# Pair sums of a CIN kernel as three passes on rounded parts

### Which function is being tuned?

```python
def _cin_layer(X0, Xi, W, b):
    H = W.shape[0]
    F0_, Fi = (X0.shape[1], Xi.shape[1])
    Wr = W.reshape(H, F0_, Fi)
    return jnp.einsum('hjk,bjd,bkd->bhd', Wr, X0, Xi) + b[None, :, None]
X0 = embedded_features
Xi = X0
res = []
for W, b in Ws:                      # three layers
    Xi = _cin_layer(X0, Xi, W, b)
    res.append(Xi.sum(axis=2))
return jnp.concatenate(res, axis=1)
```

### What was edited?

The pair sum becomes a `split_matmul` of three passes on rounded parts (type fp32r) of x2 and of the diagonal arrangement. x2 is rounded by ScalarE at chunk 6 of the next tile, and GpSimd subtracts to get the remainder behind its third addition of that tile. The step's x is rounded and its remainder taken in the same way, once per step at the first tile. The diagonal arrangement is then filled by 16 transfers from these on-chip parts, where before 8 came from device memory. `w0_a` and `w0_b` now share memory with `out1` and `out2`.

```diff
-PAIR_AT, SAVE_AT = 4, 6
+PAIR_AT, SAVE_AT, SPLIT_AT, XN_AT = 4, 6, 6, 4
...
-        diag = [sb(f"diag{p}", [P, TILES, TILE_B, JX]) for p in range(2)]
+        xn_h = sb("xn_h", [P, TILES, JX], F32R)
+        xn_l = sb("xn_l", [P, TILES, JX], F32R)
+        diag_h = [sb(f"diag_h{p}", [P, TILES, TILE_B, JX], F32R) for p in range(2)]
+        diag_l = [sb(f"diag_l{p}", [P, TILES, TILE_B, JX], F32R) for p in range(2)]
...
             def place_diag(g):
-                for b in range(TILE_B):
-                    rows = slice(b * EMB, (b + 1) * EMB)
-                    sp.dma_start(diag[g % 2][rows, :, b, :],
-                                 x_row[g * P + b * EMB:g * P + (b + 1) * EMB, :, :]).then_inc(s_diag[g % 2], 16)
+                sp.wait_ge(s_xnl, g + 1)
+                for diag, parts in ((diag_h, xn_h), (diag_l, xn_l)):
+                    for b in range(TILE_B):
+                        rows = slice(b * EMB, (b + 1) * EMB)
+                        sp.dma_start(diag[g % 2][rows, :, b, :].bitcast(F32),
+                                     parts[rows, :, :].bitcast(F32)).then_inc(s_diag[g % 2], 16)
...
-            sp.wait_ge(s_clear, 2)
-            place_diag(0)
             for g in range(NSTEPS):
...
                     load_xn(g + 1)
-                    if g > 0:
-
-                        sp.wait_ge(s_pair, TILES * g)
-                    place_diag(g + 1)
+                if g == 0:
+                    sp.wait_ge(s_clear, 4)
+                if g > 1:
+
+                    sp.wait_ge(s_pair, TILES * (g - 1))
+                place_diag(g)
...
-                pe.wait_ge(s_x2, tile + 1)
+                pe.wait_ge(s_x2l, tile + 1)
...
-                pe.matmul(pair_ps[:, :, :], x2[tile % 2][:, :], diag[par][:, t, :, :],
-                          start=True, stop=True).then_inc(s_pair, 1)
+                split_matmul(pair_ps[:, :, :], x2_h[tile % 2][:, :], x2_l[tile % 2][:, :],
+                             diag_h[par][:, t, :, :], diag_l[par][:, t, :, :], True, True).then_inc(s_pair, 1)
...
+            def round_xn(g):
+                if g > 0:
+
+                    act.wait_ge(s_diag[(g - 1) % 2], DIAG_LOADS * ((g - 1) // 2 + 1))
+                act.activation(xn_h[:, :, :], xn[g % 2][:, :, :], ACT.Copy).then_inc(s_xnh, 1)
+
+            def round_x2(tile):
+                act.wait_ge(s_x2, tile + 1)
+                if tile >= 2:
+                    act.wait_ge(s_pair, tile - 1)
+                act.activation(x2_h[tile % 2][:, :], x2[tile % 2][:, :], ACT.Copy).then_inc(s_x2h, 1)
...
+                    if c == XN_AT and t == 0:
+                        round_xn(g)
+                    if c == SPLIT_AT and tile >= 1:
+                        round_x2(tile - 1)
                     weigh(tile, c)
             save_pair(NTILES - 2)
+            round_x2(NTILES - 1)
             save_pair(NTILES - 1)
...
+            def low_x2(tile):
+                pool.wait_ge(s_x2h, tile + 1)
+                pool.tensor_tensor(x2_l[tile % 2][:, :], x2[tile % 2][:, :], x2_h[tile % 2][:, :].bitcast(F32),
+                                   ALU.subtract).then_inc(s_x2l, 1)
+
+            def low_xn(g):
+                pool.wait_ge(s_xnh, g + 1)
+                pool.tensor_tensor(xn_l[:, :, :], xn[g % 2][:, :, :], xn_h[:, :, :].bitcast(F32),
+                                   ALU.subtract).then_inc(s_xnl, 1)
...
                     add(whole, whole, prod[k][:, :, :], chained + k).then_inc(s_chain, 1)
+                    if k == 2 and tile >= 1:
+                        low_x2(tile - 1)
+                    if k == 2 and tile % TILES == 0:
+                        low_xn(tile // TILES)
...
                 if tile >= 2:
-                    pool.wait_ge(s_pair, tile - 1)
+
+                    pool.wait_ge(s_x2l, tile - 1)
...
+            low_x2(NTILES - 1)
```

More of the change, by code:

```diff
@@ L117, in cin_kernel @@
         x_ps = psum("x_ps", [P, STEP])
-        w0_a = sb("w0_a", [P, ZT, HID])
-        w0_b = sb("w0_b", [P, ZT, HID])
         w0_h = sb("w0_h", [P, ZT, HID], F32R)
@@ L143, in cin_kernel @@
         x2 = [sb(f"x2_{p}", [P, HID]) for p in range(2)]
+        x2_h = [sb(f"x2_h{p}", [P, HID], F32R) for p in range(2)]
+        x2_l = [sb(f"x2_l{p}", [P, HID], F32R) for p in range(2)]
         pair = sb("pair", [P, JX, GROUP_B])
@@ L148, in cin_kernel @@
         out2 = sb("out2", [P, BATCH])
+        w0_a = out1[:, 0:ZT * HID].rearrange("p (g m) -> p g m", m=HID)
+        w0_b = out2[:, 0:ZT * HID].rearrange("p (g m) -> p g m", m=HID)
         s_w0_in = sem("s_w0_in")
@@ L182, in cin_kernel @@
         s_x2 = sem("s_x2")
+        s_x2h = sem("s_x2h")
+        s_x2l = sem("s_x2l")
+        s_xnh = sem("s_xnh")
+        s_xnl = sem("s_xnl")
         s_pair = sem("s_pair")
@@ L195, in cin_kernel @@
         CHAIN = NA + 1
-        DIAG_LOADS = 16 * TILE_B
+        DIAG_LOADS = 16 * 2 * TILE_B
         FIRST_SLOTS = (0, 2, 5, XSLOTS)
@@ L561, in add @@
                 return pool.tensor_tensor(out_, in0, in1, ALU.add)
-            for par in range(2):
-                pool.memset(diag[par][:, :, :, :], 0.0).then_inc(s_clear, 1)
+            def low_x2(tile):
[6 more added lines that the diff above has]
+                                   ALU.subtract).then_inc(s_xnl, 1)
+            for diag in diag_h + diag_l:
+                pool.memset(diag[:, :, :, :].bitcast(F32), 0.0).then_inc(s_clear, 1)
             for q in range(CHUNKS):
```

### Where does the old version spend its time?

How to read it: one execution, slowest core, us unless ns; L and a number is a source line. 1 busy time by engine, 2 the same in 40 slices (tenths; PEclk the granted TensorE clock), 3 DMA queues, 4 the chain that set the end, 5 groups by cost and what they waited for, 6 DMA issues and landing times.

```text
span 1186.6 us, 20506 instructions
## 1 busy us (share of the span) xinstructions
PE 1159.3 (98%) x5328; PEld 954.7 (80%) x5328; DVE 1005.7 (85%) x2965; ACT 916.2 (77%) x2989; POOL 921.1 (78%) x912
## 2 busy tenths in 40 slices
PE   4999999999999999999999999999999999999996
PEld 2888888888888888888888888888888888888885
DVE  5999996999879997899969999699996999969972
ACT  4888885888768886788858888588885888868882
POOL 4888885888768887788867888588885888858883
PEclk9999999999999999999999999999999999999998
DMA  8322220122221122221122221122220222202001
GB/s 303 153 86 86 86 84 17 72 86 86 86 80 33 60 86 86 84 86 36 54 87 85 85 86 48 42 86 85 85 86 4 86 86 86 85 7 82 7 1 54
DMA packets 32837, 89.73 MB, mean 76 GB/s; under 512 B 22096, under 2 KB 26448, under 8 KB 28496
## 3 DMA queue, kind: packets, MB, share of 16 engines
q1 hardware_dynamic: 32000, 87.45, 20.5%
q10 hardware_dynamic: 720, 0.98, 0.3%
HBM read 86.84 MB, written 1.57 MB: 75 GB/s over the span
## 4 chain that ended last, share of the span: by engine, by line
PE 94%; POOL 3%; DMA 1%; DVE 1%; issue 1%; ACT 0%; POOLq 0%; ACTq 0%; DVEq 0%
PE y L261 23%; PE y L259 23%; PE y L260 23%; PE third L310 6%; PE third L299 6%; PE x_ps L259 4%; PE x_ps L261 4%; PE x_ps L260 4%; POOL acc_a L561 3%; DMA w_b<-w0b 1%; PE x_ps L272 1%; POOL x L561 0%; DVE z_l L455 0%; ACT z_h L350 0%; ACT prod L376 0%
## 5 line engine op out<-in xcount | busy, mean ns | idle before, releaser
L561 POOL TENSOR_TENSOR acc_a<-acc_a,prod 128x512 f32<-128x512 f32 x512 | 663.6, 1296 | 185.1 <-ACT prod L376 147.8
L376 ACT ACTIVATE prod<-y,xn 128x128 f32<-128x128 f32 x2048 | 585.9, 373 | 191.8 <-PE y L261 173.9
L486 DVE SCALAR_TENSOR_TENSOR acc_d<-y,xn,acc_d 128x128 f32<-128x128 f32 x2176 | 615.4, 342 | 75.7 <-PE y L261 72.3
L259 PE MATMUL y<-w_h,x_h 128*128 128x512 f32 (+1 forms) x1280 | 531.7, 415 | 1.7 <-DVE x_l L461 1.7
L261 PE MATMUL y<-w_h,x_l 128*128 128x512 f32 (+1 forms) x1280 | 498.0, 389 | 0.0
L260 PE MATMUL y<-w_l,x_h 128*128 128x512 f32 (+1 forms) x1280 | 497.6, 389 | 0.0
L260 PEld LDWEIGHTS y<-w_l,x_h 128*128 128x128 f32 x1280 | 241.9, 189 | 56.4
L259 PEld LDWEIGHTS y<-w_h,x_h 128*128 128x128 f32 x1280 | 241.4, 189 | 56.7 <-DVE x_l L461 2.0
L261 PEld LDWEIGHTS y<-w_h,x_l 128*128 128x128 f32 x1280 | 241.0, 188 | 50.4
L376 ACT ACTIVATE acc_a<-y,xn 128x128 f32<-128x128 f32 x512 | 146.6, 374 | 35.3 <-PE y L261 30.0
L350 ACT ACTIVATE z_h<-z 128x512 fp32r<-128x512 f32 (+1 forms) x221 | 133.8, 606 | 9.2 <-DVE z L444 5.9
(11 more groups left out here) (36 smaller groups left out, 533.5 us busy)
## 6 DMA issues: line engine op xcount, KB each, us to landing
xa<-x_all SPq DMA_DIRECT2D x31, 2304.0 KB, 8.5
diag<-x_row SPq DMA_DIRECT2D x256, 10.0 KB, 2.0
xn<-x_row SPq DMA_DIRECT2D x32, 80.0 KB, 8.0
w_s<-w SPq DMA_DIRECT2D x1, 2496.0 KB, 14.4
pair<-w SPq DMA_DIRECT2D x9, 256.0 KB, 15.8
out<-out SPq DMA_DIRECT2D x3, 512.0 KB, 2.6
xa<-x_all SPq DMA_DIRECT2D x1, 1024.0 KB, 10.0
xa<-x_all SPq DMA_DIRECT2D x1, 768.0 KB, 7.5
```

Source lines behind the costliest of these rows:

```text
L259: pe.matmul(out_, w_h, m_h, start=start, stop=False)
L376: last = act.activation(dst[:, s, :], y[bank][:, s, :], ACT.Copy, scale=xn[g % 2][:, t, CJ * c + s:CJ * c + s + 1])
L486: step = dve.scalar_tensor_tensor(out=acc, in0=y[bank][:, s, :], scalar=x, in1=acc if f else b1_row[:, :], op0=ALU.mult, op1=ALU.add)
L561: return pool.tensor_tensor(out_, in0, in1, ALU.add)
```

### What were the times without the change?

| | |
|---|---|
| median of 3 runs | 1190.03 us (1189.29 to 1190.05) |
| profiled execution, its own time | 1188.42 us |
| its span in the trace | 1186.6 us |
| granted TensorE clock, mean | 0.994 |
| busy TensorE matmul | 1159.3 us (98%) |
| busy VectorE | 1005.7 us (85%) |
| busy ScalarE | 916.2 us (77%) |
| busy GpSimd | 921.1 us (78%) |
| chain that ended last: TensorE, GpSimd | 94%, 3% |

### What did the forecast say?

The prediction took TensorE to bound the kernel, with GpSimd the bound at the end, and summed 1190.0 - 12.6 + 3 + 1 to about 1181.5 us. It gave 8 times in 10 between 1176 and 1190 us.

### Did it help?

New time over old: 1.0379, so slower.

The changed kernel is slower: 1234.01 us (median of 4 runs, 1232.65 to 1238.13) against 1189.66 us for the kernel before beside it. The ratio is 1.0379, 95% interval [1.0354, 1.0405]. The forecast was 1181.5 us.

The account below looks back on a forecast made before the run.

Parts of the forecast that it names:

- The saving on TensorE: At each pair sum, three rounded passes take 0.44 us instead of 0.54: 0.10 us saved each, 12.6 us in all.
- The load on GpSimd: In each tile, GpSimd's added subtraction costs 0.35 us more, plus 0.5 us per step: 33.3 us a step, just enough.
- The strongest counter-argument: In 24 steps without layer 2, GpSimd pays 0.57 us per tile, 34.2 us a step: about 1202 us; slower 0.15.
- The give-back at the end: At the kernel's end, GpSimd bounds: five longer tiles, the last rounding and its remainder give back some 3 us.
- the one on the diagonal's loads: At the kernel's start, the diagonal's loads stand behind the large loads: perhaps 1 us of stall, once.

### Why was the prediction wrong?

**The saving on TensorE was right.** The forecast said that three rounded passes of 320 columns hold the array for 0.44 us, where one f32 matmul held it for 0.54. The trace after has 0.43 us. Over 128 tiles that is some 13 us, and it was kept: in three variants of the changed kernel that do the same arithmetic and have the diagonals in time, the kernel takes 1179 to 1181 us, against 1188.6 for the kernel before beside them.

**The load on GpSimd was about right in size.** The forecast added 0.35 us to a saturated tile of 7.85 us and 0.5 us to a step, and called a step of 33.3 us just short enough. Measured were 8.11 us for a plain tile and 8.60 us for one with the step's remainder, 3 x 8.11 + 8.60 = 32.9 us a step. The subtraction of 0.46 us thus cost 0.26 us. It falls between two additions of a chain, each of which waits for the one before: in one tile of the trace after, additions of 1.3 us start 1.44 us apart without it (576.81 and 578.25) and 1.67 us apart with it (578.25 and 579.92). The strongest counter-argument, that GpSimd's step would outgrow TensorE's, did not come true: with the diagonals' parts made and the diagonals filled a step ahead, and the same GpSimd work (998.4 us busy), the kernel took 1180.8 us.

**The give-back at the end was right in size.** At the end of the kernel TensorE waits for GpSimd's last x2, so GpSimd's longer tiles count there; the forecast gave them 3 us. From the last layer-2 stretch inside the loop to the end, the variant that fills a step's diagonals by 8 transfers of twice the size takes 148.6 us (1029.67 to 1178.3) and the kernel before 146.7 us (1039.88 to 1186.6), although 14 pair sums of that stretch are 0.10 us shorter each: 1.9 + 1.4 = 3.3 us.

**The step that failed is the one on the diagonal's loads.** The forecast looked at them only at the start of the kernel, behind the large loads there, and gave them "perhaps 1 us of stall, once". They stalled TensorE in 25 of the 32 steps. In step 0 the stall was indeed 1.3 us, but by the same path as later: the issuing queue stood waiting for the remainder for 9.0 us, the remainder came at 37.52, the issues from 38.10 on, the pair sum at 50.55. The large loads were not what it waited for, so that figure was right by luck. Before the change a step's diagonals came straight from device memory and were issued during the step before. After it they depend on two operations of the same step. GpSimd's remainder of x waits in its queue until the third addition of the step's first tile, 6 us after ScalarE has rounded x in a step in the middle of the trace (582.02 to 588.04). Then 16 transfers go out one behind the other, 0.64 us apart, which is 10.2 us and more, and the last lands 1.8 us later. From the remainder to the pair sum 13.2 us pass in that step, and TensorE comes to the pair sum 2.4 us too early there and up to 3.5 us elsewhere.

**This is the main cause of the measured outcome: the diagonals arrived late, in 25 waits of TensorE, 40.7 us in all.** Three runs show it, each of which left the arithmetic alone. With the diagonals filled a step earlier the kernel took 1180.8 us, with half as many issues of twice the size 1179.7 us, and with the remainder ahead of GpSimd's first addition, 4.2 us earlier, 1178.9 us. Either term alone, the queue or the serial issue, was enough to take away; they add up on one path, and only the sum was too long.

**The waits cost more than their length.** The changed kernel and the variant with 8 transfers of twice the size have the same 5456 matmuls. Their spans differ by 1232.5 - 1178.3 = 54.2 us. Of this 69.4 - 30.9 = 38.5 us is time in which TensorE is not busy, and 1163.1 - 1147.4 = 15.7 us is longer busy time. Most of the latter is the clock: by the mean granted clock of 0.983 and 0.993, (1 - 0.983) x 1232.5 - (1 - 0.993) x 1178.3 = 12.7 us of time at full speed were lost (an estimate; where the other 3 us come from stays open). In a stretch with a wait of 2.4 us the granted clock was 0.95 on average, and behind the wait the 512-column passes started 0.43 us apart, not 0.23, which are the half and the full level (1.2 and 2.4 GHz). The Trainium skill's page "TensorE: Matmul & The Clock Gate", in the part on the clock gate, says that the throttled state is the default and that activity releases it; the trace agrees, with 0.43 us a pass after the wait and 0.23 us a few passes later.

**Why the waits came back.** A wait gives the next step's diagonals no lead, as a step's remainder hangs on GpSimd, GpSimd on ScalarE's products, and these on TensorE's passes behind the wait. The chain of the changed kernel goes round through these engines (TensorE 32%, GpSimd 31%, issue queue 19%), where TensorE alone had 94% before. In two steps in a row of the changed kernel TensorE stood ready for the pair sum 10.3 us after the first issue (553.96 to 564.22, 588.64 to 598.90), but the last diagonal landed 11.4 and 12.6 us after it; in the second step one issue took 1.46 us. Only in the seven steps in which layer 2's passes lie just ahead of this pair sum (from 184.1 to 196.7 us for the first) did TensorE come late enough; in each of the other 25 it waited.

**What could have been read ahead of time.** The trace of the kernel before already held the cost of an issue, in the view of the old diagonal's tile (duration ns min/median/max):

```profile
L217 SPq DMA_DIRECT2D diag<-x_row x256: 561/594/6505, 10.8 to 1117.2; - x128
```

Sixteen times 0.6 us is nearly 10 us, more than a tile's 8 to 9 us, and the diff puts it between the third addition of a step's first tile and the pair sum two tiles later.

### What carries over to other kernels?

When a change makes a transfer depend on a computed value, add up the whole path from that value to the consumer: the producer's queue, the number of issues times their spacing, the landing. Compare it with the time until the consumer comes by, in every repetition and not only at the start. The Trainium skill's page "DMA: Bandwidth & Descriptors", in its rules for kernel authors, advises to coalesce many small transfers and to issue early and wait late; this case agrees with both: half the issues at the same bytes gave 1179.7 us, and the same issues a step earlier 1180.8 us, where the change as made took 1234.0 us.

### What did the runs show of the hardware?

A transfer between on-chip tiles cost its issuing queue 0.64 us whether it moved 10 or 20 KB. In the changed kernel it landed after 1.8 us (10 KB, median) and with 20 KB after 1.9 us, hardly sooner than the 2.0 us of the same 10 KB from device memory in the kernel before. With the remainder taken ahead of GpSimd's first addition, the median for the high parts was 2.2 us.

Of TensorE's 25 waits for a diagonal, six were followed by passes at half rate, and the length of the wait alone does not tell which. Behind waits of 1.82, 1.85, 1.97, 2.05, 2.38 and 3.48 us (up to 863.76, 1047.64, 303.53, 382.82, 601.28 and 1195.45) the granted clock fell to its half level. Behind three waits of 2.08, 2.12 and 2.13 us (up to 680.58, 268.01 and 716.26) it stayed at the full level, with passes 0.23 us apart.
